# Channel attention: scores of each image in three banks with their own exponentials, first-pass chunks and shift rows in three banks in turn

**Profiler page.** One profiled execution on the slowest core, in us unless ns is written; L12 is line 12 of the kernel. 1 busy time (PEld: TensorE's weight loads), 2 busy tenths in 40 slices (PEclk: granted clock), 3 DMA queues, 4 the chain that ended last, 5 costly groups with the idle time before them and its releaser, 6 DMA issues.

```text
span 9271.1 us, 238737 instructions
## 1 busy us (share of the span) xinstructions
PE 8051.0 (87%) x105962; PEld 3962.6 (43%) x105962; DVE 5567.3 (60%) x9800; ACT 4800.4 (52%) x6549; POOL 3962.9 (43%) x2198
## 2 busy tenths in 40 slices
PE   5898988989888897988979889798897988979889
PEld 3344443434434344443444434444344443444434
DVE  3756747567475674756747566575665756657465
ACT  4454554545545455454554545545455454554545
POOL 1452534525345253452624426244262543625436
PEclk9898998989989899998999989889898998989989
DMA  0000000000000000000000000000000000000000
GB/s 12 8 9 8 2 15 2 9 8 2 15 2 9 8 2 15 2 9 8 2 15 2 9 8 2 15 2 9 8 2 15 2 9 8 2 15 2 9 1 9
DMA packets 14533, 67.65 MB, mean 7 GB/s; under 512 B 8672, under 2 KB 9408, under 8 KB 9408
## 3 DMA queue, kind: packets, MB, share of 16 engines
q1 hardware_dynamic: 13504, 52.37, 1.5%
HBM read 26.67 MB, written 25.69 MB: 6 GB/s over the span
## 4 chain that ended last, share of the span: by engine, by line
PE 66%; DVE 19%; ACT 8%; issue 4%; POOL 3%; SPq 1%; DMA 0%; POOLq 0%; DVEq 0%; ACTq 0%
PE ps L827 20%; PE ps L796 11%; PE ps L816 9%; DVE nm L1144 6%; PE ps L838 5%; DVE nmax L964 2%; PE ps L730 2%; PE ps L724 2%; PE ps L611 2%; DVE ex L973 2%; DVE inv L1194 2%; PE ps L616 2%; PE ps L762 2%; PE ps L632 1%; PE ps L659 1%
## 5 line engine op out<-in xcount | busy, mean ns | idle before, releaser
L1144 DVE TENSOR_REDUCE nm<-ps 128x1 f32<-128x448 f32 x5600 | 3356.5, 622 | 1384.6 <-PE ps L796 1367.0
L386 POOL TENSOR_TENSOR psum<-p 128x896 f32<-128x896 f32 x1344 | 2841.6, 2114 | 2354.5 <-ACT p L570 2354.5
L570 ACT ACTIVATE p<-ps 128x896 f32<-128x896 f32 (+1 forms) x2800 | 2566.0, 917 | 2272.1 <-PE ps L816 2269.4
L827 PE MATMUL ps<-p,vt 128*32 128x448 f32 x22400 | 2723.3, 543 | 7.1 <-ACT acc L577 6.7
L796 PE MATMUL ps<-kst,qst 96*32 96x448 bf16 x21952 | 2207.6, 374 | 237.2 <-DVE nm L1144 195.8
L816 PE MATMUL ps<-qst,kst 99*32 99x448 bf16 x21952 | 1701.2, 356 | 13.2 <-ACT qst L560 13.2
L796 PEld LDWEIGHTS ps<-kst,qst 96*32 96x32 bf16 x21952 | 635.6, 95 | 1537.3 <-DVE nm L1144 896.7
L816 PEld LDWEIGHTS ps<-qst,kst 99*32 99x32 bf16 x21952 | 694.2, 97 | 623.1 <-issue 347.6
L827 PEld LDWEIGHTS ps<-p,vt 128*32 128x32 f32 x22400 | 724.0, 111 | 421.7 <-ACT p L570 88.1
L349 POOL TENSOR_TENSOR ex<-ex,rden 128x784 f32<-128x784 f32 x256 | 414.0, 1639 | 1005.0 <-DVE rden L986 1005.0
L838 PE MATMUL ps<-psum,ones 128*32 128x224 f32 x10752 | 806.5, 353 | 36.6 <-POOL psum L391 36.6
(11 more groups left out here) (187 smaller groups left out, 8342.0 us busy)
## 6 DMA issues: line engine op xcount, KB each, us to landing
x<-in_x SPq DMA_DIRECT2D x16, 1568.0 KB, 6.5
out<-y SPq DMA_DIRECT2D x16, 1568.0 KB, 5.1
vec<-in_qkv_b SPq DMA_DIRECT2D x24, 0.1 KB, 1.5
sel<-in_sel SPq DMA_DIRECT2D x1, 144.0 KB, 2.5
spread<-in_spread SPq DMA_DIRECT2D x1, 128.0 KB, 2.5
wproj<-in_proj_w SPq DMA_DIRECT2D x8, 4.0 KB, 1.6
wfc<-in_fc_w SPq DMA_DIRECT2D x3, 32.0 KB, 2.1
wqk<-in_WqT SPq DMA_DIRECT2D x6, 2.0 KB, 1.9
```

The lines of the kernel that those rows point to most:

```text
L386: nc.gpsimd.tensor_tensor(psum2[:, kk % RS, :, :], p[:, 2 * kk % RING, :, :], p[:, (2 * kk + 1) % RING, :, :], ALU.add).then_inc(s_p2s, 1)
L570: nc.scalar.activation(p[0:m, t % RING, :, :], ps[0:m, bank(b, t):bank(b, t) + 2, 0:BQ], ACT.Exp).then_inc(s_p, 1)
L827: last = mm(ps[r:r + 32, 4, 0:BQ], vt[:, t, r:r + 32], p[:, t % RING, r // C, :], start=t == 0, stop=t == TILES - 1)
L1144: v.tensor_reduce(nm2[0:m, g, i, e:e + 1], ps[0:m, 6 + n % 2, 0:EC], X_AXIS, ALU.max).then_inc(s_m, 1)
```

**Starting point.**

| | before |
|---|---|
| measured time, median of 3 | 9260.2 us |
| profiled execution, time / span | 9272.93 / 9271.1 us |
| mean granted TensorE clock | 0.927 |
| busy: TensorE / VectorE / ScalarE / GpSimd | 8051.0 / 5567.3 / 4800.4 / 3962.9 us |
| exponentials (L570) | 2800, 917 ns each |
| row maxima of chunks (L1144) | 5600, 622 ns each |
| TensorE chunk (L796) idle for a maximum (L1144) | 195.8 us in 631 waits |
| TensorE chunk (L796) idle for the shift copy (L560) | 37.0 us in 80 waits |
| TensorE shift rows (L807) idle for their parts (L1188) | 38.1 us in 32 waits |
| granted clock from 5000 to 5200 us (second pass) | 1.00 of full speed |

**Task.**

```python
def _L3_conv_ref(x, Wq, Wk, Wv):
    B, Cc, H, W = x.shape
    N = H * W                                   # 3136
    xf = x.reshape(B, Cc, N)
    q = jnp.einsum('oc,bcn->bno', Wq, xf)       # 8 channels
    k = jnp.einsum('oc,bcn->bon', Wk, xf)
    v = jnp.einsum('oc,bcn->bon', Wv, xf)
    energy = jnp.einsum('bno,bom->bnm', q, k)   # 3136 x 3136 for each image
    attn = jax.nn.softmax(energy, axis=-1)
    out = jnp.einsum('bcm,bnm->bcn', v, attn)
    return out.reshape(B, Cc, H, W) + x
```

**Change tried.** Each score tile of one image goes to the next of banks 0, 1, 2, with an exponential of its own; bank 3 becomes a third chunk bank. Chunks and shift rows take banks 3, 6, 7 in turn, in the order in which TensorE issues them, and each waits for the last user of its bank alone. No tile goes without chunks, and the shift rows come at tile 21 in place of 20. The 56 chunks ahead of the second pass keep banks 6 and 7.

```diff
@@ -72,8 +72,8 @@
 assert VGN == ECN
 BOXES = 3
 AHEAD = 2
-DONE, SHIFTS = 19, 20
-SLOTS = TILES - 2
+DONE, SHIFTS = 19, 21
+SCORE_BANKS, CHUNK_BANKS = (0, 1, 2), (3, 6, 7)
 DENS = {5: 0, 6: 1} | {2 * k + 3: k for k in range(2, SUMS - 1)}
 LAST_DEN, INVERT, SPREAD = 1, 1, 3
 
@@ -111,7 +111,7 @@
 
 def slot(b, t):
 
-    return b * SLOTS + t - (2 if t > SHIFTS else 0)
+    return b * TILES + t
 
 
 def dealt(at):
@@ -125,16 +125,38 @@
 
 def chunks(b, t):
 
-    return [] if DONE <= t <= SHIFTS else list(range(dealt(slot(b, t)), dealt(slot(b, t) + 1)))
-
-
-RESUMED = {n for b in range(BLOCKS - 2) for n in (dealt(slot(b, SHIFTS + 1)), dealt(slot(b, SHIFTS + 1)) + 1)}
+    return list(range(dealt(slot(b, t)), dealt(slot(b, t) + 1)))
+
+
+def first_pass():
+
+    for n in range(CH0):
+        yield "chunk", n
+    for i in range(2):
+        yield "shift", i
+    for b in range(BLOCKS - 1):
+        for t in range(TILES):
+            for n in chunks(b, t):
+                yield "chunk", n
+            if t == SHIFTS:
+                for i in range(2):
+                    yield "shift", 2 * b + 2 + i
+
+
+ITEMS = list(first_pass())
+BANK_OF = {item: 6 + place % 2 if place < CH0 + 2 else CHUNK_BANKS[place % 3] for place, item in enumerate(ITEMS)}
+LAST_IN = {item: next((e for e in reversed(ITEMS[:place]) if BANK_OF[e] == BANK_OF[item]), None) for place, item in enumerate(ITEMS)}
 assert all(dealt(slot(b, DONE)) >= needed(b + 1) for b in range(BLOCKS - 1))
 
 
-def bank(b, t):
-
-    return 2 * ((b * TILES + t) % 2)
+def chunk_bank(kind, n):
+
+    return BANK_OF[kind, n]
+
+
+def score_bank(b, t, i):
+
+    return SCORE_BANKS[(2 * (b * TILES + t) + i) % 3]
 
 
 def half_strip(pair, strip, half):
@@ -381,11 +403,11 @@
                     t0, k0 = (pr * BLOCKS + b) * TILES, (pr * BLOCKS + b) * SUMS
                     u0 = (pr * BLOCKS + b) * (SUMS + 1)
                     for kk in range(SUMS):
-                        pool.wait_ge(s_p, t0 + 2 * kk + 2)
+                        pool.wait_ge(s_p, 2 * (t0 + 2 * kk + 2))
                         pool.wait_ge(s_dn, k0 + kk - RS + 1) if b > 0 or kk >= RS else pool.wait_ge(s_dn, k0)
                         nc.gpsimd.tensor_tensor(psum2[:, kk % RS, :, :], p[:, 2 * kk % RING, :, :], p[:, (2 * kk + 1) % RING, :, :],
                                                 ALU.add).then_inc(s_p2s, 1)
-                    pool.wait_ge(s_p, t0 + TILES)
+                    pool.wait_ge(s_p, 2 * (t0 + TILES))
                     pool.wait_ge(s_p2s, u0 + SUMS)
                     tail = psum2[0:LAST, (SUMS - 1) % RS, :, :]
                     nc.gpsimd.tensor_tensor(tail, tail, p[0:LAST, (TILES - 1) % RING, :, :], ALU.add).then_inc(s_p2s, 1)
@@ -557,17 +579,19 @@
                     for i in range(2):
                         act.wait_ge(s_nrow, n1 * 2 + i + 1)
                         q0, q1 = first_tiles(b)[0] * MT, min(ENDS[b] * MT, N)
-                        nc.scalar.activation(qst[KP:KA, i, q0:q1], ps[KP:KA, 6 + i, 0:q1 - q0], ACT.Copy).then_inc(s_shift, 1)
+                        nc.scalar.activation(qst[KP:KA, i, q0:q1], ps[KP:KA, chunk_bank("shift", 2 * b + i), 0:q1 - q0],
+                                             ACT.Copy).then_inc(s_shift, 1)
 
                 def weights(b, t):
 
                     n1, m = (pr * BLOCKS + b) * TILES + t, tile_rows(t)
-                    act.wait_ge(s_et, n1 + 1)
                     if b > 0 or t >= RING:
                         act.wait_ge(s_av, n1 - RING + 1)
                         b1, t1 = divmod(b * TILES + t - RING, TILES)
                         act.wait_ge(s_p2s, (pr * BLOCKS + b1) * (SUMS + 1) + t1 // 2 + 1)
-                    nc.scalar.activation(p[0:m, t % RING, :, :], ps[0:m, bank(b, t):bank(b, t) + 2, 0:BQ], ACT.Exp).then_inc(s_p, 1)
+                    for i in range(2):
+                        act.wait_ge(s_et, 2 * n1 + i + 1)
+                        nc.scalar.activation(p[0:m, t % RING, i, :], ps[0:m, score_bank(b, t, i), 0:BQ], ACT.Exp).then_inc(s_p, 1)
 
                 def sums_out(b):
 
@@ -782,18 +806,23 @@
                             last = mm(ps[0:KP, 2 + 2 * i + j, 0:EC], sel[:, i, j, :], parts[:, c % 3, :], start=True, stop=True)
                     last.then_inc(s_sq2, 1)
 
+                def free_bank(kind, n):
+
+                    if LAST_IN[kind, n] is None:
+                        pe.wait_ge(s_shift, pr * BLOCKS * 2)
+                        return
+                    before, m = LAST_IN[kind, n]
+                    if before == "chunk":
+                        pe.wait_ge(s_m, pr * CH + m + 1)
+                    else:
+                        pe.wait_ge(s_shift, pr * BLOCKS * 2 + m + 1)
+
                 def score_chunk(n):
 
                     g, e, i = CHUNKS[n]
-                    if n in RESUMED:
-                        b = next(b for b in range(BLOCKS) if n < dealt(slot(b + 1, 0)))
-                        pe.wait_ge(s_shift, (pr * BLOCKS + b + 2) * 2)
-                    elif n >= 2:
-                        pe.wait_ge(s_m, pr * CH + n - 1)
-                    else:
-                        pe.wait_ge(s_shift, pr * BLOCKS * 2)
+                    free_bank("chunk", n)
                     for r in range(0, tile_rows(g), 32):
-                        last = mm(ps[r:r + 32, 6 + n % 2, 0:EC], qst[0:KP, i, g * MT + r:g * MT + r + 32], kst[0:KP, i, e * EC:e * EC + EC],
+                        last = mm(ps[r:r + 32, chunk_bank("chunk", n), 0:EC], qst[0:KP, i, g * MT + r:g * MT + r + 32], kst[0:KP, i, e * EC:e * EC + EC],
                                   start=True, stop=True)
                     last.then_inc(s_e, 1)
 
@@ -802,25 +831,27 @@
                     n1 = pr * BLOCKS + b
                     pe.wait_ge(s_nmp, n1 + 1)
                     for i in range(2):
+                        free_bank("shift", 2 * b + i)
                         for j, g in enumerate(first_tiles(b)):
                             m = tile_rows(g)
-                            last = mm(ps[KP:KA, 6 + i, j * MT:j * MT + m], nmp[:, g, i, :], ident16[:, 0:m], start=True, stop=True)
+                            last = mm(ps[KP:KA, chunk_bank("shift", 2 * b + i), j * MT:j * MT + m], nmp[:, g, i, :], ident16[:, 0:m], start=True, stop=True)
                         last.then_inc(s_nrow, 1)
 
                 def scores3(b, t):
 
-                    if b > 0 or t >= 2:
-                        pe.wait_ge(s_p, (pr * BLOCKS + b) * TILES + t - 1)
                     for i in range(2):
+                        m = 2 * (b * TILES + t) + i
+                        if m >= 3:
+                            pe.wait_ge(s_p, 2 * pr * BLOCKS * TILES + m - 2)
                         for r in range(0, tile_rows(t), 32):
-                            last = mm(ps[r:r + 32, bank(b, t) + i, 0:BQ], kst[:, i, t * MT + r:t * MT + r + 32], qst[:, i, b * BQ:b * BQ + BQ],
-                                      start=True, stop=True)
-                    last.then_inc(s_et, 1)
+                            last = mm(ps[r:r + 32, score_bank(b, t, i), 0:BQ], kst[:, i, t * MT + r:t * MT + r + 32],
+                                      qst[:, i, b * BQ:b * BQ + BQ], start=True, stop=True)
+                        last.then_inc(s_et, 1)
 
                 def numerators(b, t):
 
                     n1 = (pr * BLOCKS + b) * TILES + t
-                    pe.wait_ge(s_p, n1 + 1)
+                    pe.wait_ge(s_p, 2 * (n1 + 1))
                     if t == 0:
                         pe.wait_ge(s_acc, pr * BLOCKS + b)
                     for r in range(0, 2 * C, 32):
@@ -899,7 +930,7 @@
                     score_chunk(n)
                 pe.wait_ge(s_vto, pr * ECN + ECN)
                 shift_rows(0)
-                pe.wait_ge(s_p, pr * BLOCKS * TILES)
+                pe.wait_ge(s_p, 2 * pr * BLOCKS * TILES)
                 pe.wait_ge(s_shift, pr * BLOCKS * 2 + 2)
                 scores3(0, 0)
                 for b in range(BLOCKS):
@@ -1141,7 +1172,7 @@
                     g, e, i = CHUNKS[n]
                     m = tile_rows(g)
                     dve.wait_ge(s_e, pr * CH + n + 1)
-                    v.tensor_reduce(nm2[0:m, g, i, e:e + 1], ps[0:m, 6 + n % 2, 0:EC], X_AXIS, ALU.max).then_inc(s_m, 1)
+                    v.tensor_reduce(nm2[0:m, g, i, e:e + 1], ps[0:m, chunk_bank("chunk", n), 0:EC], X_AXIS, ALU.max).then_inc(s_m, 1)
 
 
                 def leave(c):
```

**Estimate beforehand.** TensorE was taken to bound the kernel where the change acts. A gain of 13 us in each of 16 pairs, about 210 us, less 20 us on ScalarE, led to 9,065 us, between 8,990 and 9,190.

**Outcome.** The edit saved 1.6% of the run time.

The change took the time from 9270.73 to 9119.05 us (medians of 4 runs each; 9100.9 to 9149.75 after): a ratio of 0.9843, 95% interval 0.9801 to 0.9884. A second measurement of the same kernel gave 9128.67 us, ratio 0.9853 (0.9828 to 0.9877).

What follows compares the result with a forecast made beforehand.

Steps and rivals of the forecast that it cites:

- the third chunk bank: Second pass: lets TensorE run one chunk further ahead, about 0.95 us, more than either VectorE stop.
- The size of the stops: Second pass: three TensorE stops a block cost some 0.75, 0.6 and 0.75 us; about 11 us a pair.
- the two stops of VectorE: Chunks behind the reciprocal and the final multiply and add wait for maxima: 1.35 us together, in five blocks a pair.
- The wait for the shift copy: After the pause a chunk waits for ScalarE's copy of shift rows; 0.75 us in six blocks a pair should go.
- The wait for the shift parts: TensorE's wait for the shift parts, 38 us over the kernel, should go as well, 2 us a pair.
- The cost on ScalarE: Split exponentials add 0.17 us a tile; new wait only behind shift copies, about 0.2 us a block, 20 us in all.
- the feared wait in every tile: Numerators wait for the second exponential, 0.2 us in 2,800 tiles, about 9,600 us; chance of slower 0.06.

**Why the prediction was right in the main, and what it left out.**

The time lay within the range forecast and on the side forecast: 9,065 us was predicted, 9119.05 us measured. That is 152 us less than the 9270.73 us measured beside it, where 195 less than the 9260.2 us known then were expected.

**The main cause was the one named: the third chunk bank.** It lets TensorE go on while VectorE is in its reciprocal or its final multiply and add. In the timeline after, the chunk behind the reciprocal starts 0.38 us after the scores ahead of it (0.97 before), and four blocks take 176.5 us in place of 185.8. Of the waits of chunks for maxima in the second pass, 88.9 us became 7.9. With the rest of the change left as it is and two chunk banks in place of three, the kernel took 9235.1 us, ratio to before 0.9983 (0.9956 to 1.0009): almost nothing is left. Per pair the second pass went from 323.5 to 311.8 us, and of these 11.7 us the third bank carries 9.8 (321.6 with two banks). The rest is less sure: with two banks and joint exponentials, so that of the change only the missing pause and the new place and turn of the shift rows were left, it took 323.6 us, which gives 2.1 to the own exponentials and nothing to the pause. But that kernel took 1.1 us longer than the one before in its last block, where there are neither chunks nor pause, in the main for a reason that stays open.

**The size of the stops was right.** About 2.1 us a block was estimated for the pause and the two stops of VectorE, from the idle times printed and 0.2 us each for the lost overlap; 2.3 us came. The 11 us a pair of that sum stand against 11.7 measured, 11.2 of them outside the last block. One count was off: six waits a pair for the shift copy were put in, and before there were five (80 in 16 pairs), of 0.46 us on average and not 0.56.

**The wait for the shift copy went, but not because the pause did.** The prediction counted 0.75 us a block for the chunk that waits for ScalarE to copy the shift rows, and said that it would go because these rows come one tile later and take a bank in turn. The 37.0 us did go; what they need is a third bank in that turn. With two banks in turn, no pause and the later tile, the wait moved to the shift rows, which then idled 40.3 us for maxima. With three banks, the pause kept and the earlier tile, neither wait was left, and the kernel took 9039.0 us, less than the change, with a second pass of 310.2 us against 311.8.

**What the missing pause might cost was put at nothing.** Around the shift rows of block 0 the changed kernel waits 13.1 us in all for maxima, 0.84 us in the pair looked at, and the kernel with the pause kept does not. Of these 0.84 us, 0.17 come from VectorE's backlog behind the shift parts. The rest comes from an order of banks that is not TensorE's there: the change's text has chunks and shift rows take their banks in the order in which TensorE issues them, and in block 0 a third chunk of the tile is dealt its bank ahead of the shift rows and issued behind them. This division is read from the timeline and the code, not from a run.

**The wait for the shift parts was the wrong term.** Its 38 us were counted as gone, 2 us a pair. They fell to 34.3 us in 17 waits of up to 2.1 us: one wait a pair, ahead of block 0, and one more. Ahead of block 0 TensorE has nothing else to do, and no bank helps. The trace before already showed it: 33.8 of the 38.1 us lay there, so 0.3 us a pair was all that could go.

**The cost on ScalarE did not come.** 20 us were set aside for the exponential behind the shift copies. Two exponentials back to back took 0.98 us, not 2 x 0.541, and against 0.917 for the joint one that is 0.06 us more a tile, not 0.17. TensorE's numerators show no idle time for an exponential, so neither this cost nor the feared wait in every tile came. The Trainium skill, "ScalarE: Activation LUTs", section "What ACT_TABLE_LOAD costs", says that back-to-back ACTIVATEs overlap by about 93 ns; the trace agrees, with 1.08 - 0.98 = 0.10 us.

**What was left out: the first passes.** In the profiled executions the 16 second passes became 189.6 us shorter, against 190 by the terms added up (210 less 20). That is in part luck: 34 us that did not go with the shift parts and 20 us that were not lost on ScalarE offset each other in part, and own exponentials were not counted on to bring anything. But the prediction took all else to stay as it was, and the first passes, the part of each pair up to the second pass, with the layers ahead of it, became 21.5 us longer in all. In 7 of 16 (4 before; 8 when measured again) TensorE's clock stays at 1.2 GHz for some 58 us ahead of the second pass, which costs about 12 us each. The changed kernel's mean clock was 0.913 to 0.920 in its eight runs, while 26 runs of the kernel before gave 0.925 to 0.931. The new order of chunks does not bring this with it: with one more reciprocal of 1.55 us at the end of each pair, the same kernel took 9076.0 us in place of 9128.7, with 1 such first pass in place of 8; with two more, 9094.8 us and 2. So a small shift in the timing of a pair changes how often the long low stretch is met. That it is the moment at which the next pair begins is likely but not shown: the added work also lengthens TensorE's idle time there, and even one and the same kernel, the one with two chunk banks, ran at mean clocks from 0.913 to 0.934. The Trainium skill, "TensorE: Matmul & The Clock Gate", section "What's actually happening", describes the activity window behind the clock as free-running; a delay that changes how often the clock stays low agrees with that, though no run here shows the window itself, and by which rule a given pair meets the low stretch stays open.

**What to carry to other kernels.**

Where an engine that empties buffers has other work in its queue now and then, count how long that work is against the depth of the rotation: with two banks a detour of 1.55 us cost the feeding engine 0.6 us each time, with three nothing, though the work was the same. Deal the buffers in the order in which they are really filled: in the one block where a chunk was issued out of that order, a rotation of three was no deeper than two or one, and by the timeline and the code this is why TensorE waited there. Once the buffer is deep enough, judge remedies made for the shallow one (a pause, a fixed place) by a run of their own: here the kernel with the pause kept was the fastest, at 9039.0 us. And where parts of a kernel run at two clock levels, compare the time of the stretch that was changed, because the rest may shift by tens of microseconds for a reason that lies in the timing alone.

**What the runs showed of the hardware.**

Adding 1.55 us of work to each of 16 pairs made this kernel 53 us faster (9128.7 to 9076.0 us), through the clock: its mean rose from 0.915 to 0.926, and first passes with TensorE at 1.2 GHz for some 58 us ahead of the second pass fell from 8 of 16 to 1. The time of this kernel therefore hangs on a delay that has nothing to do with its work. The kernel with two chunk banks shows how wide it can scatter: its ten runs lay between 9180.8 us, at a mean clock of 0.934, and 9308.3 us, at 0.913.
